# Graph attention with a routed FFN: gathered edge rows replaced by rows picked on TensorE

**Trace summary.** How to read it: one execution, slowest core, us unless ns; L and a number is a source line. 1 busy time by engine, 2 the same in 40 slices (tenths; PEclk the granted TensorE clock), 3 DMA queues, 4 the chain that set the end, 5 groups by cost and what they waited for, 6 DMA issues and landing times.

```text
span 1236.8 us, 11297 instructions
## 1 busy us (share of the span) xinstructions
PE 660.3 (53%) x2540; PEld 488.0 (39%) x2540; DVE 744.4 (60%) x1860; ACT 427.8 (35%) x1137; POOL 772.2 (62%) x821
## 2 busy tenths in 40 slices
PE   0710353356335642464336543564365759999990
PEld 0610332244223432343224422343254736767670
DVE  6712386558665775568555866577677864444435
ACT  3640243134322442144323432344232532222220
POOL 5677777777777777777777777777720024444430
PEclk9955667687678776777677667876687569999995
DMA  8563344443444434344344434444394211111217
GB/s 280 196 122 107 108 110 107 110 111 108 108 108 110 110 106 110 108 112 109 106 111 108 112 105 110 111 109 107 104 298 141 85 35 61 64 64 65 65 44 257
DMA packets 78788, 142.20 MB, mean 115 GB/s; under 512 B 22113, under 2 KB 50243, under 8 KB 78595
## 3 DMA queue, kind: packets, MB, share of 16 engines
q0 software_dynamic: 38992, 108.47, 31.5%
q1 hardware_dynamic: 37147, 30.44, 8.1%
q10 hardware_dynamic: 2584, 2.56, 0.6%
HBM read 125.57 MB, written 16.48 MB: 115 GB/s over the span
## 4 chain that ended last, share of the span: by engine, by line
POOL 49%; PE 19%; issue 18%; DVE 7%; DMA 3%; PEldq 1%; PEld 1%; ACT 1%; SPq 0%; DVEq 0%; POOLq 0%; ACTq 0%
POOL ring L530 49%; PE psum L728 7%; PE psum L750 6%; PE psum L740 2%; PE psum L588 2%; DMA ring<-in_x 1%; PEldq L640 1%; PEld psum L638 1%; PE psum L680 1%; PE psum L717 1%; DVE acc L1477 1%; DVE acc L1478 1%; ACT ring L900 1%; PE psum L671 1%; DVE ring L1040 1%
## 5 line engine op out<-in xcount | busy, mean ns | idle before, releaser
L530 POOL DMA_INDIRECT ring<-h_tab,srcP x664 | 633.0, 953 | 202.4 <-issue 202.4
L638 PE MATMUL psum<-ring,shared 128*128 128x260 f32 x1328 | 391.3, 452 | 446.9 <-DVE acc L1130 389.4
L638 PEld LDWEIGHTS psum<-ring,shared 128*128 128x128 f32 x1328 | 286.7, 224 | 538.2 <-DVE acc L1130 405.4
L844 ACT ACTIVATE shared<-iota_f,Dcol 128x128 f32<-128x128 f32 x664 | 202.0, 386 | 33.0 <-PEq L640 33.0
L1217 DVE TENSOR_TENSOR ring<-ring,psum 128x2048 f32<-128x2048 f32 x83 | 189.8, 2287 | 2.8
L862 ACT ACTIVATE Ex<-Z 128x128 f32<-128x128 f32 x21 | 6.5, 309 | 516.5 <-DVE Z L1184 516.5
L1130 DVE TENSOR_TENSOR acc<-acc,psum 128x260 f32 x332 | 140.1, 422 | 60.9 <-PEq L640 24.0
L1152 DVE STREAM_TRANSPOSE TB<-ring 128x128 f32<-128x128 f32 x21 | 8.4, 402 | 225.0 <-DMA ring<-h_tab,srcP 224.9
L540 POOL DMA_INDIRECT ring<-z_tab,ring x47 | 45.5, 969 | 113.4 <-DVEq L1430 99.4
L546 POOL DMA_INDIRECT ys_tab<-shared,ring x47 | 45.9, 977 | 93.9 <-DVE shared L1453 93.9
L946 ACT ACTIVATE RS_all<-psum,tail_consts 128x128 f32<-128x128 f32 x188 | 53.7, 369 | 145.5 <-PE psum L740 145.5
(11 more groups left out here) (293 smaller groups left out, 664.4 us busy)
## 6 DMA issues: line engine op xcount, KB each, us to landing
ring<-h_tab,srcP POOLq DMA_INDIRECT x664, 2.8
ring<-in_L_ffn_W SPq DMA_DIRECT2D x16, 512.0 KB, 10.0
h_tab<-ring SPq DMA_DIRECT2D x10, 260.0 KB, 2.6
ring<-in_x SPq DMA_DIRECT2D x1, 2432.0 KB
z_tab<-ring SPq DMA_DIRECT2D x2, 1024.0 KB, 4.4
ring<-ys_tab SPq DMA_DIRECT2D x4, 512.0 KB, 8.8
ring<-ys_tab ACTq DMA_DIRECT2D x4, 512.0 KB, 9.5
out<-acc SPq DMA_DIRECT2D x4, 512.0 KB
```

What stands on the lines that cost most here:

```text
L530: pool.indirect_dma_start(out=ring[:, t % RING, :], out_offset=None, in_=h_tab, in_offset=bass.IndirectOffsetOnAxis(ap=srcP[:, t:t + 1], a ...
L638: pe.matmul(sums[G_at % NSUM][:, 0:MW], dst_oh[:, n % OHB, 2 * g + r, :], ring[:, t % RING, :], start=(r == 0), stop=(r == 1))
L844: last = act.activation(dst_oh[:, n % OHB, k, :], iota_f[:, :], ACT.Square, scale=-1.0, bias=Dcol[:, t:t + 1])
```

**Timings so far.**

| | us |
|---|---|
| runs | 1234.86, 1235.09, 1236.58 (median 1235.09) |
| profiled execution | 1238.64 |
| its span | 1236.8 |

**Computes.**

```python
# x (2500, 256), edges src, dst (80000), dst sorted
h = einsum('nf,hfo->nho', layernorm(x), W)             # 4 heads of 64
scores = leaky_relu(e_s[src] + e_d[dst], 0.2)          # e_s, e_d: h . a_src, h . a_dst
alpha = softmax of scores over the edges of each dst
x = x + relu(segment_sum(alpha * h[src], dst))
xn = layernorm(x) * gamma + beta
w, experts = softmax(top2(xn @ Wr + br))               # 8 experts
x = x + sum_k w_k * (gelu(xn @ W1[e_k] + b1[e_k]) @ W2[e_k] + b2[e_k])
```

**Modification.** The rows of `dst` are loaded once, each with the row behind it, and their differences (row q less row q+1; for the last q the first row with its sign turned) stand in `row_step`, with one more column that counts rows. `passed[q, n]` is 1 where node n lies above the last entry of row q, and always for the last q. A product of `passed` with `row_step` then leaves in PSUM each node's row, with its sign turned, and the number of rows passed. ScalarE counts by sign from PSUM and copies the number of rows. The root and the first two copies stand behind all 20 counts.

```diff
@@ -123,11 +123,17 @@
         w_ext = early(KF * wide).rearrange("p (k w) -> p k w", k=KF)
         a_bc = early(2 * HF).rearrange("p (s f) -> p s f", s=2)
         w_tmp = early(2 * HF).rearrange("p (s f) -> p s f", s=2)
-        q_tmp = early(NB * Q).rearrange("p (b q) -> p b q", b=NB)
+        q_tmp = early(Q)
         diag = early(Q)
         ends_i = early(1, i32)
         ends_f = early(1)
-        drow = early(NB * RL, i32).rearrange("p (u j) -> p u j", u=NB)
+        row_here, row_next = early(RL, i32), early(RL, i32)
+        row_step = early(RL + 1)
+        inner = row_step[:, RL:RL + 1]
+        end_1, end_of = early(1), early(NB)
+        passed = early(NB * P).rearrange("p (b n) -> p b n", b=NB)
+        signs = early(NB * RL).rearrange("p (u h j) -> p u h j", u=NB, h=2)
+        first_sign = early(1)
         brow = early(RL, i32)
         lay = early(TG * 2 * P, i32).rearrange("p (g e) -> p g e", g=TG)
         lay_d, lay_s = lay[:, :, 0:P], lay[:, :, P:2 * P]
@@ -142,7 +148,6 @@
         corner = early(P)
         st0 = early(NB * 6).rearrange("p (b s) -> p b s", s=6)
         mean, rstd, sm1, sm2, qn, node_id, node_half = (early(NB) for _ in range(7))
-        qi = early(NB, i32)
         start = early(NB + 1)
         qb, qbm, cnt, S_col, p128 = (early(1) for _ in range(5))
         qbi = early(1, i32)
@@ -287,14 +292,15 @@
         s_const, s_pool, s_dve = sem("s_const"), sem("s_pool"), sem("s_dve")
         x_in, w_in, a_in, ends_in = (sem(n) for n in ("x_in", "w_in", "a_in", "ends_in"))
         pads_set, bigs_set, ed_filled = sem("pads_set"), sem("bigs_set"), sem("ed_filled")
-        row_diag, row_ends, q_ready = sem("row_diag"), sem("row_ends"), sem("q_ready")
+        row_diag, row_ends, steps_in = sem("row_diag"), sem("row_ends"), sem("steps_in")
+        step_made, passed_made, selected = sem("step_made"), sem("passed_made"), sem("selected")
         qb_ready, half_ready, counted, ds_put = (sem(n) for n in ("qb_ready", "half_ready", "counted", "ds_put"))
+        q_copied = sem("q_copied")
         brow_in, S_diag, S_done = sem("brow_in"), sem("S_diag"), sem("S_done")
         chunks_ready, lay_in = sem("chunks_ready"), sem("lay_in")
         lay_ready, lay_T, lay_copied = sem("lay_ready"), sem("lay_T"), sem("lay_copied")
         cols_T, row_made, rows_in = sem("cols_T"), sem("row_made"), sem("rows_in")
         rs_stored, rs_in = sem("rs_stored"), sem("rs_in")
-        rows_got = [sem(f"rows_got{u}") for u in range(NB)]
         var_ready, std_ready = sem("var_ready"), sem("std_ready")
         X_SETS = ((0, NB),)
         wext_ready = sem("wext_ready")
@@ -353,12 +359,16 @@
                 skip_runtime_bounds_check_because="counts of a path that is bounded by its construction")[1]
 
         NCONST = 9
+        FEW = 4
         LAYOUT_AT = (6, 7, 8)
 
         @block.sync
         def _(sp):
             with nc.allow_non_contiguous_dma(reason="one element a row"):
                 sp.dma_start(ends_i[0:Q, :], dst_rows[:, RL - 1:RL]).then_inc(ends_in, 16)
+            for to, frm in ((row_here[0:Q, :], dst_rows), (row_next[0:Q - 1, :], dst_rows[1:Q, :]),
+                            (row_next[Q - 1:Q, :], dst_rows[0:1, :])):
+                sp.dma_start(to, frm).then_inc(steps_in, 16)
             ds_rows = ds_tab.rearrange("c (n p) -> c n p", n=2)
             for n, chunks in enumerate((dst_chunks, src_chunks)):
                 sp.dma_start(ds_rows[:, n, :], chunks).then_inc(ds_put, 16)
@@ -497,11 +507,6 @@
             pool.indirect_dma_start(
                 out=brow, out_offset=None, in_=dst_rows,
                 in_offset=bass.IndirectOffsetOnAxis(ap=qbi[:, 0:1], axis=0)).then_inc(brow_in, 16)
-            pool.wait_ge(q_ready, 1)
-            for b in range(NB):
-                pool.indirect_dma_start(
-                    out=drow[:, b, :], out_offset=None, in_=dst_rows,
-                    in_offset=bass.IndirectOffsetOnAxis(ap=qi[:, b:b + 1], axis=0)).then_inc(rows_got[b], 16)
             pool.wait_ge(chunks_ready, 1)
             pool.wait_ge(ds_put, 32)
             for g in range(TG):
@@ -565,9 +570,26 @@
             pe.wait_ge(row_diag, 1)
             pe.matmul(bank[7][:, 0:Q], ones[0:Q, :], diag[0:Q, :], start=True, stop=True)\
               .then_inc(row_ends, 1)
-            pe.wait_ge(S_diag, 1)
-            pe.matmul(bank[7][:, Q:Q + NB + 1], ones[0:NB + 1, :], diagS[0:NB + 1, :], start=True, stop=True)\
-              .then_inc(S_done, 1)
+            def select(b):
+                u = 2 * (b % 3)
+                pe.wait_ge(passed_made, 1 if b < FEW else 2)
+                if b >= 3:
+                    pe.wait_ge(counted, b - 2)
+                    pe.wait_ge(q_copied, b - 2)
+                half = RL // 2
+                pe.matmul(bank[u][:, 0:half], passed[0:Q, b, :], row_step[0:Q, 0:half], start=True, stop=True)
+                pe.matmul(bank[u + 1][:, 0:half + 1], passed[0:Q, b, :], row_step[0:Q, half:RL + 1],
+                          start=True, stop=True).then_inc(selected, 1)
+
+            pe.wait_ge(step_made, 1)
+            for b in range(NB):
+                select(b)
+                if b == 5:
+                    pe.wait_ge(S_diag, 1)
+                    pe.matmul(bank[7][:, Q:Q + NB + 1], ones[0:NB + 1, :], diagS[0:NB + 1, :],
+                              start=True, stop=True).then_inc(S_done, 1)
+            pe.wait_ge(counted, NB)
+            pe.wait_ge(q_copied, NB)
 
             def transposes(i):
                 pe.wait_ge(xn_ready, 2 * i + 2)
@@ -776,9 +798,11 @@
 
             def count(b):
 
-                act.wait_ge(rows_got[b], 16)
-                act.activation(drow[:, b, :], drow[:, b, :], ACT.Sign, scale=-1.0, bias=node_half[:, b:b + 1],
-                               accum_out=start[:, b:b + 1]).then_inc(counted, 1)
+                act.wait_ge(selected, b + 1)
+                u = 2 * (b % 3)
+                act.activation(signs[:, b, :, :], psum[:, u:u + 2, 0:RL // 2], ACT.Sign,
+                               bias=node_half[:, b:b + 1], accum_out=start[:, b:b + 1]).then_inc(counted, 1)
+                act.activation(qn[:, b:b + 1], bank[u + 1][:, RL // 2:RL // 2 + 1], ACT.Copy).then_inc(q_copied, 1)
 
             def x_root(n):
                 lo, hi = X_SETS[n]
@@ -793,17 +817,12 @@
                                ACT.Copy).then_inc(xT_copied, 1)
 
             act.wait_ge(half_ready, 1)
-            for b in range(12):
+            act.activation(first_sign, node_half[:, 0:1], ACT.Sign)
+            for b in range(NB):
                 count(b)
             x_root(0)
-            for b in range(12, 17):
-                count(b)
             turned(0)
-            for b in range(17, 19):
-                count(b)
             turned(1)
-            for b in range(19, NB):
-                count(b)
 
             def layout_copies(n):
                 act.wait_ge(lay_T, n + 1)
@@ -980,19 +999,28 @@
              .then_inc(row_diag, 1)
 
 
+            c.link(v.tensor_scalar(inner[0:Q, :], pcol[0:Q, :], Q - 1.5, None, ALU.is_lt))
+            c.link(v.scalar_tensor_tensor(end_1[0:Q, :], ends_f[0:Q, :], 1.0, inner[0:Q, :], ALU.add, ALU.mult))
+            c.link(v.tensor_scalar(end_of[0:Q, :], iota_f[0:Q, 0:NB], -float(P), end_1[0:Q, 0:1], ALU.mult, ALU.add))
+
+            def node_passes(lo, hi):
+                v.tensor_tensor(passed[0:Q, lo:hi, :], iota_f[0:Q, :].unsqueeze(1).broadcast_to([Q, hi - lo, P]),
+                                end_of[0:Q, lo:hi].unsqueeze(2).broadcast_to([Q, hi - lo, P]), ALU.is_ge)\
+                 .then_inc(passed_made, 1)
+
+            node_passes(0, FEW)
             v.wait_ge(row_ends, 1)
-            c.link(v.tensor_scalar(q_tmp[:, 0, :], bank[7][:, 0:Q], p128[:, 0:1], None,
+            c.link(v.tensor_scalar(q_tmp, bank[7][:, 0:Q], p128[:, 0:1], None,
                                    ALU.is_lt, ALU.add, accum_out=qb[:, 0:1]))
             c.link(v.tensor_scalar(qbm[:, :], qb[:, :], float(Q - 1), None, ALU.min))
             v.tensor_copy(qbi[:, :], qbm[:, :]).then_inc(qb_ready, 1)
-            c.link(v.tensor_tensor(q_tmp, bank[7][:, 0:Q].unsqueeze(1).broadcast_to([P, NB, Q]),
-                                   node_id[:, :].unsqueeze(2).broadcast_to([P, NB, Q]), ALU.is_lt))
-            c.link(v.tensor_reduce(qn[:, :], q_tmp, AX.X, ALU.add))
-            c.link(v.tensor_scalar(qn[:, :], qn[:, :], float(Q - 1), None, ALU.min))
-            v.tensor_copy(qi[:, :], qn[:, :]).then_inc(q_ready, 1)
-
+            v.wait_ge(steps_in, 48)
+            v.scalar_tensor_tensor(row_step[0:Q, 0:RL], row_here[0:Q, :], inner[0:Q, 0:1], row_next[0:Q, :],
+                                   ALU.mult, ALU.subtract).then_inc(step_made, 1)
             v.tensor_scalar(node_half, node_id, -0.5, None, ALU.add).then_inc(half_ready, 1)
 
+
+            node_passes(FEW, NB)
 
             v.wait_ge(brow_in, 16)
```

**Effect.** About level: a run takes 0.13% more time than it did.

| | before | changed |
|---|---|---|
| median, 32 runs each | 1235.72 | 1237.48 |
| range | 1233.36 to 1237.50 | 1236.16 to 1238.83 |
| profiled execution | 1238.64 | 1238.20 |
| its span | 1236.8 | 1236.4 |

The changed kernel takes 1.0013 of the time before, interval 1.0008 to 1.0019: slower by about 1.7 us. In a second comparison, on another chip, it was 1.0007 (0.9998 to 1.0016), so the loss is between nothing and 0.2%. The forecast was 1230.8 us.

The account below looks back on a forecast made before the run. The start of GpSimd's 664 main gathers was taken to bound the kernel: the first moves from 73.53 to about 69 us through earlier normalising and a warm TensorE. 1235.1 minus 4.3 gives 1230.8 us, range 1227.5 to 1235.2.

Parts of the forecast that it names:

- 4.3 us less until the first main gather: GpSimd's first main gather, at 73.53 us before, was to start at about 69; 4.3 us off the whole kernel.
- the selection: On TensorE, about 1.1 us a node block, about 2.3 while slow; from 7 us it ends at about 33.
- x before 23: The x load no longer shares DMA engines with gathers, so it lands before 23 us, not at 25.2.
- the block starts: They reach VectorE about 3 us later than 13.6, their product standing behind six selections; statistics then start at about 23.
- GpSimd's time was not on the path: The removed 20 gathers fill GpSimd until 35.9, but it then waits 4.31 us for the scatter positions anyway.
- left it at 34.5: The layer norm's root, now behind all the counts, comes at about 34.5 us, as before.
- the start of the main gathers decides: GpSimd issues 664 main gathers, one every 1.25 us; a microsecond won before 73.53 is one of the whole.
- the other way that the forecast named: TensorE slow through all selections, 20 times 2.3 us; root near 55, kernel about 1253 us; any slower result had chance 0.11.
- the warm TensorE: TensorE is warm by the time normalising starts, saving 2 to 3 us of the first transposes and projection.
- normalising started 2.2 us earlier than before, as forecast: VectorE's normalising, at 37.01 us before, was to start about 2 us earlier.

Follow-up runs that it names:

- a run at 73.61: Changed kernel with the block-start product behind the second selection and the root behind 14 counts, not 20: 1235.60 us, ratio 0.9990 to the kernel before.
- one at 72.67: Kernel before with 90 added products on TensorE between the spread of the block starts and the first transposes: 1236.32 us, ratio 0.9998.

**Why the prediction was wrong.**

The forecast was 1230.8 us against 1235.1, by 4.3 us less until the first main gather. Measured was 1237.48 against 1235.72 us, slower by a factor of 1.0013 (1.0008 to 1.0019).

**The step that failed: the loads of the edge rows had no price.** The forecast let the selection of rows on TensorE begin at 7 us and had x before 23; the loads that both depend on stand nowhere in its sum, neither their time nor what they hold up. They landed 10.1 to 10.5 us after the start, and kept SyncE from issuing x until then.

**The main cause: these loads keep only four to five of the 16 DMA engines busy.** In a run in which SyncE issued nothing behind the loads of 125 and 124 rows of 2,560 bytes, the DMA engines were 0.26 to 0.30 busy until 6 us; 5 of 16 is 0.31. With the same rows in loads of 112 and of 13, 12 or 1 rows the share was 0.86, they landed at 5.64, and the kernel took 0.9972 (0.9963 to 0.9981) of the time before, against 1.0013 and 1.0007 with the loads as changed: these loads cost 0.35 to 0.41%, 4 to 5 us, by these ratios, and 3.1 to 3.6 us by the start of the first main gather. The Trainium skill, "DMA: Bandwidth & Descriptors", section "Why a DMA increments its semaphore by 16 and not by 1", says that a transfer uses the largest number of engines up to 16 that divides the slowest dimension of both its sides; that is 5 for 125 rows, 4 for 124 and 16 for 112. By that rule, the trace agrees: 0.26 to 0.30 for the first two, 0.86 for the third. The traces don't name the engines.

**The slow loads cost on two ways that meet.** They delay the selection, which runs 24 us from wherever it starts. The layer norm's root on ScalarE stands behind all its counts, and VectorE's statistics behind the block starts, which TensorE spreads after six selections; so both come late, and VectorE starts to normalise at 38.61 us, where the kernel before does at 37.01. And the loads hold up the queue: SyncE's issue of the second layout transfer took 7.22 us and ended as the rows landed, so that x was issued at 10.41 us and not at 2.81. In the changed kernel VectorE doesn't wait for x, as the block starts come later still. But in a run with the block starts spread after two selections it did: x landed at 24.84, though no gathers ran beside it; before it landed at 25.20. With the rows in pieces of 112, x was issued at 5.55 us, VectorE started on it at 22.84 and to normalise at 34.85.

**Right: GpSimd's time was not on the path.** Its wait for the scatter positions grew from 4.31 to 14.14 us, because its gathers for the layout ended 9.7 us earlier and the positions came no earlier. Right too, that the gathers cost through the DMA engines: with 19 of them left out and nothing put in their place, x landed at 20.14 and not 25.20, the first main gather came at 69.11 and not 73.53, and the kernel took 1232.31 us against 1236.32. But x isn't the whole of these 4 us: in that run ScalarE's counts no longer wait for gathers, so the root came at 30.54 and not 34.27, and by these rows about half of the gain needs that. The changed kernel can't have that half, since its root stands behind 20 counts, and the forecast rightly left it at 34.5; with the rows in pieces of 112 it came at 34.29.

**Right: the start of the main gathers decides, to about a microsecond.** Over the runs the first main gather moved between 69.11 and 76.31 us and the ratio to the kernel before between 0.9965 and 1.0027. Between these ends the order isn't strict: a run at 73.61 had the ratio 0.9990, one at 72.67 had 0.9998. From the last main gather to the end the traces took 328.1 to 329.6 us, whatever TensorE did early: 90 products added in its idle time to the kernel before left the time as it was (0.9998, 0.9989 to 1.0007). How the changed kernel's first main gather can be only 0.19 us late in the first pair of traces while the medians differ by 1.7 us is not settled; its second trace had the first main gather at 74.22, 0.69 after the 73.53 of before.

**Late by the same cause: the block starts.** The forecast put them 3 us later, at about 16.6, because their product stands behind six selections. They came at 20.49, since the selections themselves started 4.4 us late; with the rows in pieces of 112 they came at 16.74, as forecast. In the changed kernel they set the start of the statistics, at 26.60. With this product behind the second selection and the layer norm's root behind 14 counts and not 20, the kernel took 1235.60 us where the changed one took 1237.38, with intervals that touch.

**Right in size: the selection.** 1.1 us a block was forecast and 1.08 measured; TensorE was slow for the first two or three blocks and not throughout, so the other way that the forecast named, slow selections all through and 1253 us, did not come. But 24 us from 11.4 put the root at 38.04, where the forecast had 34.5 and the kernel before 34.27.

**Right in size, wrong in its premise: the warm TensorE.** Two to three microseconds were forecast, since the first transposes and the first projection would run at full clock behind the selection. In the changed kernel that projection took 2.76 us in one trace and 3.88 in another, against 3.89 before, so the term was worth between nothing and 1.1 us. TensorE was not at full clock by then: with the root behind all counts it idles 3.74 us between selection and transposes, and the granted clock fell from 1.00 to 0.50 (2.4 to 1.2 GHz) in that gap and came back near 43 us in one trace and near 45 in the other. The Trainium skill, "TensorE: Matmul & The Clock Gate", section "What's actually happening", says of this clock that "the default state is throttled, and activity releases the throttle"; the rows agree. Where the root stood behind 14 counts and TensorE idled 1.08 us, the granted clock was 1.00, and transposes and projection took 3.4 us from start to end where the kernel before takes 5.9: 2.5 us less, the size that the forecast had.

**What is left of the sum.** With the rows in pieces of 112 normalising started 2.2 us earlier than before, as forecast. Transposes and projection ran at the low clock for the most part and gave about 1 us and not 2 to 3. The first main gather came at 70.64, where the forecast had 69.

**What to carry to other kernels.**

Work taken off an engine that then waits for another brings nothing by itself; ask what else it used. Here it was the DMA engines in front of the load that heads the path, and ScalarE's wait for the gathers; together they were worth 4 us. Cost a new load by the engines that its shape gives it, not by its bytes, and look at what stands behind it in the same queue: 125 rows and 112 plus 13 are the same bytes and differed by 3 to 5 us of the kernel. If a term of the sum is an engine's full clock, look at how long the engine idles just before; an order chosen elsewhere (here the root behind all counts) can make that gap. A DMA share that stays at a small fraction (here 0.26 to 0.30) while something waits for a load is the sign to look for.

**What the runs showed of the hardware that was not expected.**

- 640 KB of edge rows, issued from 1.2 to 2.2 us in loads of 125 and 124 rows with nothing of SyncE's behind them, landed at 10.24, with a DMA share of 0.26 to 0.30 at 82 to 115 GB/s until 6 us; in loads of 112 rows and rests the share was 0.86 between 2.2 and 4 us, at 249 GB/s, and they had landed by 5.64.
- SyncE's issue can be held up by loads ahead of it: 7.22 us for one transfer, against 0.69 in the kernel before and 1.50 with the rows in pieces of 112. With the layout transfers moved behind x, it was the second load of x whose issue took 11.49 us.
- In the kernel before, the granted clock on record is 1.00 from 36 to 44 us, though the first projection takes 3.89 us and later ones 1.95. In the second trace of the changed kernel the record shows 0.50 from 38 to 44 us, with the same lengths (3.88 and 1.95). The record of the kernel before doesn't explain its durations.
